# First layer of a two-layer graph kernel: x and W0 as pairs of 2-byte numbers, x scaled per node on the chip and transposed by DMA

## The chip, the core and the metric

The kernel runs on one core of a Trainium2 chip. The core has a matrix engine (TensorE, PE in the rows, with its weight loads as PEld), three engines for elementwise work (VectorE as DVE, ScalarE as ACT, GpSimd as POOL) and SyncE (SP), whose queue here issues nearly all DMA transfers. Each engine works through its own instructions in the order in which they were written, and waits on semaphores. The metric is the time of one execution on the device in microseconds (us). Three executions of the kernel before gave 2360.51, 2361.57 and 2362.04 us.

## What is computed

There are 128 graphs of 128 nodes with 512 features. For each graph, cut to what matters:

```python
# layer 0
deg = sum(adj, -1); agg = (adj @ x) / max(deg, 1e-6)
x1 = layernorm(x + relu(concat([x, agg], 2) @ W0.T))        # W0: 512 x 1024
# layer 1
H = (adj != 0); w = adj[0]                                   # first row
Dn = 1 / (H @ w);  Be = 1 / H.sum(0)
conv(v, W, b) = Dn * (H @ (Be * (H.T @ (v @ W.T)))) + b
h = layernorm(relu(conv(x1, W1, b1)), gamma, beta)           # 1024 wide
out = layernorm(x1 + conv(h, W2, b2) + x1)
```

All inputs and the output are 4-byte floats, and products are formed from pairs: each operand is split into a high part and a low part (the rest), and three products, high by high, high by low and low by high, are summed in PSUM.

## The kernel before

Graphs are worked on in pairs (even and odd), and the work of a pair is spread over several iterations. An iteration with even number i does the first layer of graphs i and i+1, the first product of the second layer (over W1, by seven block products) of the pair i-2, its layer norm and the product over W2 (`w2_high_passes`, `w2_low_passes`) of i-4 and i-5, and the last aggregation and the store of the pair i-6. What each engine does in an iteration is written out by hand in one function `iteration(i, e)` per engine, and this order decides everything; there are 64 pairs, and six iterations at either end have fewer parts.

The first layer of a graph, as the change and the prediction touch it. `load_x` brings x_pair, which the host has laid out as x beside its transpose, 512 KB per graph, into one of four slots of `x_in`. ScalarE rounds the transposed half to `xT_hi` (`xT_high`), and VectorE forms the rest `xT_lo` (`xT_low`). TensorE multiplies them with `w0_hi` and `w0_lo`: `xw_high_passes` (8 products of 128x512) and `xw_low_passes` (4) give x times the second half of W0 in the bank `xw_ps`; `l0_high_passes` (8) and `l0_low_passes` (4) give x times the first half in the bank `l0_ps`. Operands of this layer are 4-byte numbers in TensorE's reduced form (`F32R`). Then ScalarE and VectorE split `xw_ps` into `xw_hi` and `xw_lo`, and `neighbours_high` and `neighbours_low` multiply them by the transposed normalised adjacency, adding into `l0_ps`. `residual0` on VectorE adds x and writes `r0`; `stats0`, `root0`, `normalise_x1` make `x1`. `xw_high_passes` of the next graph waits for `xw_lo_done`, and its `l0_high_passes` for `r0_done`.

The second layer already uses pairs of 2-byte numbers (`F16`), whose weights are scaled by a power of two found at the start: `w1_bound` and `w2_bound` sum absolute values on ScalarE, `spread_top` puts the result on a diagonal, `spread_max` multiplies it by ones on TensorE so that each partition has all of them, and `weight_scale` takes the largest and makes a power of two of it in a chain of small VectorE instructions. Its activations z are transposed by DMA: `transpose_z` on SP's queue, after `z_complete`. Between them lie `gxB_copy`, `gxA_high` and `gxA_low` (aggregates out of `gx_ps`), `sums_high` and `sums_low` (the four sums `S`), and `product_1` to `product_7`.

At the start W0 is loaded in four pieces (`w0_loaded`) into `stage_a`. `w0_weights_high` rounds each piece to `w0_hi` as soon as it has come, and `weights_low` on VectorE makes `w0_lo`. W2 goes through the same buffer once `w0_lo` is done, and `make_v` multiplies it by beta. `warm_up` is idle TensorE work ahead of the first products.

In the rows a name has lost its buffer number, so `w_hi` is w0_hi, w1_hi or w2_hi, `l_ps` is l0_ps, `r` is r0, `x` is x1, `x_hi` is x1_hi, `hx_ps`, `hy_ps`, `hz_ps` are the banks of the seven block products, `stage_a` stands also for the buffers of the second layer's output.

Of the kernel before, what the change touches and what calls it, by code (L numbers as in the profile page):

```python
# [5 lines left out]
P = 128  # L6
# [18 lines left out]
MAX_FLOOR = 2.0 ** -100  # L25
B11, B21, B22, T1, T2, T3, T4N = range(7)
# [38 lines left out]
def two_layer_graph_kernel(nc, x_pair, adj_pair, W0T, W1T, b1, gamma_beta, W2T, b2, out):  # L65
# [12 lines left out]
    with ExitStack() as ctx:  # L78
# [7 lines left out]
        w0_hi = sb("w0_hi", [P, K0, D], F32R)  # L86
        w0_lo = sb("w0_lo", [P, K0, D], F32R)
# [4 lines left out]
        col_max = sb("col_max", [P, 2 + PIECES + KH])  # L92
        gamma_abs = sb("gamma_abs", [P, KH])
        max_diag = sb("max_diag", [P, 2, P])
        top = sb("top", [P, 2])
        top_floor = sb("top_floor", [P, 2])
        top_inv = sb("top_inv", [P, 2])
        w_scale = sb("w_scale", [P, 2])
# [15 lines left out]
        x_in = sb("x_in", [P, 4, 2 * D])  # L114
# [13 lines left out]
        xT_hi = sb("xT_hi", [P, D], F32R)  # L128
        xT_lo = sb("xT_lo", [P, D], F32R)
# [51 lines left out]
        top_ps = [hx_ps, uy_ps]  # L181


        w0_loaded = [sem(f"w0_loaded{j}") for j in range(PIECES)]
        w1_loaded = [sem(f"w1_loaded{j}") for j in range(PIECES)]
        w2_loaded = [sem(f"w2_loaded{j}") for j in range(PIECES)]
# [6 lines left out]
        w1_max_done = sem("w1_max_done")  # L193
# [14 lines left out]
        xT_hi_done, xT_lo_done, xT_used = sem("xT_hi_done"), sem("xT_lo_done"), sem("xT_used")  # L208
# [60 lines left out]
        def _(sp):  # L269
# [30 lines left out]
            def iteration(i, e):  # L300
# [18 lines left out]
                if within(i + 4, GRAPHS):  # L319
                    load_x(i + 5, 2 * (e % 2) + 1)  # L320
# [18 lines left out]
            load_x(3, 3)
# [129 lines left out]
        def _(pe):  # L469
            def hi_passes(ps, hi, w_hi, w_lo, first):  # L470

                for k in range(len(w_hi)):
                    nc.tensor.matmul(ps[:, :], hi[:, k * P:(k + 1) * P], w_hi[k], start=(first and k == 0), stop=False)  # L473
                    nc.tensor.matmul(ps[:, :], hi[:, k * P:(k + 1) * P], w_lo[k], start=False, stop=False)  # L474

            def lo_passes(ps, lo, w_hi, last):

                for k in range(len(w_hi)):
# [1185 lines left out]
```

## Time and profile before

| | |
|---|---|
| median of three executions | 2361.57 us |
| profiled execution | 2361.58 us, span 2359.5 us |
| TensorE busy | 2315.2 us, 98% of the span, 11600 instructions |
| VectorE busy | 1943.2 us, 82% |
| ScalarE busy | 1523.5 us, 65% |
| GpSimd busy | 1380.3 us, 58% |
| DMA | 193.38 MB, mean 82 GB/s; the main queue holds 31.4% of 16 engines' span |

The span is the profiled execution from its first to its last instruction; about 2 us lie around it. Matmuls are pipelined, so the durations of neighbouring ones overlap, and the time that one costs is read from the start of one to the start of the next and not from its duration. A group of lines with its busy time says what an engine does; a stretch of the timeline says who waits for whom.

### The profile page before, as it was taken

How to read it: one execution, taken by the hardware profiler on the slowest of the kernel's cores; microseconds unless marked ns; L12 is line 12 of the kernel's file. 1: busy time of each engine (PE TensorE's matmuls, PEld its weight loads, DVE VectorE, ACT ScalarE, POOL GpSimd, SP SyncE). 2: the span in 40 equal slices, each digit the busy share in tenths (PEclk: the TensorE clock that was granted, in tenths of full speed). 3: DMA queues.
4: the chain of work that ended last, by engine and by line, in shares of the span. 5: the costliest groups of instructions: out<-in, count | busy, mean ns of one | idle time of the engine just before them, and what ended most of it. 6: DMA issues, size and time to landing. Idle time of an engine off the chain costs nothing.

```text
span 2359.5 us, 43945 instructions
## 1 busy us (share of the span) xinstructions
PE 2315.2 (98%) x11600; PEld 1361.6 (58%) x11600; DVE 1943.2 (82%) x4779; ACT 1523.5 (65%) x2733; POOL 1380.3 (58%) x985
## 2 busy tenths in 40 slices
PE   7899999999999999999999999999999999999996
PEld 5465565565565565565555555555655655655652
DVE  6888888888888888888888888888888888888884
ACT  5566666666666666666666666666666666666664
POOL 3656656656556566556556556556556556566563
PEclk8999999999999999999999999999999999999998
DMA  5232332332332233233233233223323323323312
GB/s 192 56 79 72 95 81 71 89 86 72 80 92 75 76 89 81 76 85 85 77 81 89 76 77 94 76 72 98 76 72 94 81 71 95 80 71 86 76 41 63
DMA packets 328828, 193.38 MB, mean 82 GB/s; under 512 B 276720, under 2 KB 293120, under 8 KB 328640
## 3 DMA queue, kind: packets, MB, share of 16 engines
q1 hardware_dynamic: 328384, 190.90, 31.4%
q14 instruction: 170, 1.39, 0.2%
q0 software_dynamic: 256, 0.79, 0.1%
q8 instruction: 18, 0.29, 0.1%
HBM read 90.97 MB, written 33.55 MB: 53 GB/s over the span
## 4 chain that ended last, share of the span: by engine, by line
PE 94%; DVE 1%; issue 1%; ACT 0%; DMA 0%; SPq 0%; DVEq 0%; ACTq 0%
PE uy_ps L680 9%; PE uy_ps L681 9%; PE uy_ps L686 9%; PE xw_ps L473 5%; PE l_ps L473 5%; PE xw_ps L479 5%; PE l_ps L474 5%; PE xw_ps L474 5%; PE l_ps L479 5%; PE hx_ps L501 3%; PE hx_ps L502 3%; PE hx_ps L505 3%; PE hz_ps L501 2%; PE hz_ps L505 2%; PE hz_ps L502 2%; PE hy_ps L505 2%
## 5 line engine op out<-in xcount | busy, mean ns | idle before, releaser
L680 PE MATMUL uy_ps<-w_hi,zT 128*128 128x512 f16 x1024 | 391.1, 382 | 6.9 <-DVE stage_a L1379 6.9
L681 PE MATMUL uy_ps<-w_lo,zT 128*128 128x512 f16 x1024 | 389.6, 380 | 0.0
L388 POOL TENSOR_TENSOR S<-gxB 128x256 f32<-128x256 f32 x64 | 70.9, 1107 | 412.9 <-issue 391.6
L686 PE MATMUL uy_ps<-w_hi,zT 128*128 128x512 f16 x1024 | 242.6, 380 | 0.0
L811 ACT ACTIVATE z_hi<-h,mvh 128x1024 f16<-128x1024 f32 x128 | 146.2, 1142 | 130.6 <-DVE mvh L1345 103.3
L473 PE MATMUL xw_ps<-w_hi,xT_hi 128*128 128x512 f32 x512 | 220.3, 430 | 0.0
L401 POOL TENSOR_TENSOR h<-h,b_all 128x512 f32<-128x512 f32 x64 | 97.3, 1520 | 210.1 <-ACT h L924 210.1
L473 PE MATMUL l_ps<-w_hi,xT_hi 128*128 128x512 f32 x512 | 214.3, 419 | 1.8 <-DVE r L1232 1.5
L432 POOL TENSOR_SCALAR stage_a<-v_all,dn 128x512 f32<-128x512 f32 x128 | 210.6, 1645 | 0.0
L474 PE MATMUL xw_ps<-w_lo,xT_hi 128*128 128x512 f32 x512 | 202.3, 395 | 0.0
L474 PE MATMUL l_ps<-w_lo,xT_hi 128*128 128x512 f32 x512 | 202.0, 395 | 0.0
L804 ACT ACTIVATE h<-h 128x1024 f32<-128x1024 f32 x128 | 135.2, 1056 | 94.3 <-issue 90.6
L824 ACT ACTIVATE z_hi<-h,nbh,sdh 128x1024 f16<-128x1024 f32 x128 | 158.1, 1235 | 57.3 <-DVE nbh L1355 53.2
L406 POOL TENSOR_TENSOR T_diff<-T_diff,beta_rows 128x512 f32<-128x512 f32 x64 | 155.6, 2432 | 62.0 <-DVE beta_rows L1316 62.0
L431 POOL TENSOR_TENSOR stage_a<-x,b_all 128x512 f32<-128x512 f32 x128 | 163.8, 1280 | 41.2 <-DVE stage_a L1379 31.8
L418 POOL TENSOR_TENSOR h<-h,b_all 128x512 f32<-128x512 f32 x64 | 82.6, 1290 | 172.8 <-ACT h L949 172.8
L1232 DVE SCALAR_TENSOR_TENSOR r<-l_ps,x_in 128x512 f32<-128x512 f32 x128 | 88.5, 691 | 115.3 <-PE l_ps L567 111.2
L680 PEld LDWEIGHTS uy_ps<-w_hi,zT 128*128 128x128 f16 x1024 | 100.2, 98 | 141.9 <-issue 35.9
L441 POOL TENSOR_TENSOR stage_a<-stage_a,x 128x512 f32<-128x512 f32 x128 | 177.9, 1390 | 5.0
L437 POOL TENSOR_TENSOR stage_a<-stage_a 128x512 f32<-128x512 f32 x128 | 165.4, 1292 | 9.5
L479 PE MATMUL l_ps<-w_hi,xT_lo 128*128 128x512 f32 x512 | 164.6, 443 | 0.0
L1303 DVE TENSOR_TENSOR S_lo<-S,S_hi 128x1024 f16<-128x1024 f32 x64 | 78.4, 1225 | 101.8 <-issue 101.8
(203 smaller groups left out, 6726.3 us busy)
## 6 DMA issues: line engine op xcount, KB each, us to landing
x_in<-in_x_pair SPq DMA_DIRECT2D x128, 512.0 KB, 3.6
out<-stage_a SPq DMA_DIRECT2D x128, 256.0 KB, 2.3
adj_in<-in_adj_pair SPq DMA_DIRECT2D x128, 128.0 KB, 2.2
stage_a<-in_W0T SPq DMA_DIRECT2D x4, 512.0 KB, 6.7
stage_a<-in_W2T SPq DMA_DIRECT2D x4, 512.0 KB, 9.3
zT<-z_hi SPq DMA_TRANSPOSE x128, 3.3
zT<-z_lo SPq DMA_TRANSPOSE x128, 3.2
h<-in_W1T SPq DMA_DIRECT2D x2, 512.0 KB, 8.9
```

Of the source, the lines that this page charges most:

```text
L431: nc.gpsimd.tensor_tensor(base_y[:, b, :], x1[:, s, :], b2_all[:, :], ALU.add).then_inc(half_done, 1)
L432: nc.gpsimd.tensor_scalar_mul(beta_y, v_all[:, :], dn[:, p, 2:3]).then_inc(beta_done, 1)
L437: nc.gpsimd.tensor_tensor(base_y[:, b, :], base_y[:, b, :], beta_y, ALU.add).then_inc(bias_done, 1)
L441: nc.gpsimd.tensor_tensor(base_y[:, b, :], base_y[:, b, :], x1[:, s, :], ALU.add).then_inc(base_done, 1)
L473: nc.tensor.matmul(ps[:, :], hi[:, k * P:(k + 1) * P], w_hi[k], start=(first and k == 0), stop=False)
L474: nc.tensor.matmul(ps[:, :], hi[:, k * P:(k + 1) * P], w_lo[k], start=False, stop=False)
L479: done = nc.tensor.matmul(ps[:, :], lo[:, k * P:(k + 1) * P], w_hi[k], start=False, stop=(last and k == len(w_hi) - 1))
L505: done = nc.tensor.matmul(ps[:, :], lo[:, c], w1_hi[:, b, k, :], start=False, stop=(k == 1))
L680: nc.tensor.matmul(uy_ps[:, :], zT[:, s, 0, k, :], w2_hi[:, k, :], start=(k == 0), stop=False)
L681: nc.tensor.matmul(uy_ps[:, :], zT[:, s, 0, k, :], w2_lo[:, k, :], start=False, stop=False)
L686: done = nc.tensor.matmul(uy_ps[:, :], zT[:, s, 1, k, :], w2_hi[:, k, :], start=False, stop=(k == KH - 1))
L824: nc.scalar.activation(z_hi[:, :], h[:, s, :], ACT.Identity, bias=nbh[:, :], scale=sdh[:, 1:2]).then_inc(z_hi_done, 1)
```

## The change

x is loaded once, untransposed, a pair of graphs into two halves of one slot. ScalarE sums the absolute values of each partition's two rows (`sum_x`), VectorE makes a power of two of that sum in four small steps (`guard_x`, `floor_x`, `invert_x`, `scale_x`), ScalarE writes the scaled x as 2-byte `feat_hi` (`x_high`), VectorE the rest as `feat_lo` (`x_low`), both 128x1024 for the pair, and SP's queue transposes both by DMA into `xT` (`transpose_x`), one iteration ahead of TensorE. The scales are carried on: `rest_x` undoes part of them in `xw_high` and `xw_low`, `eps_x` and `keep_x` scale the layer norm's epsilon and x itself (in place), `scale_adj` the adjacency. W0 takes 2-byte pairs with one scale, found like that of W1, ahead of the first product.

The core of the diff:

```diff
-        w0_hi = sb("w0_hi", [P, K0, D], F32R)
-        w0_lo = sb("w0_lo", [P, K0, D], F32R)
+        w0_hi = sb("w0_hi", [P, K0, D], F16)
+        w0_lo = sb("w0_lo", [P, K0, D], F16)
...
+        feat_hi = sb("feat_hi", [P, 2, D], F16)
+        feat_lo = sb("feat_lo", [P, 2, D], F16)
-        xT_hi = sb("xT_hi", [P, D], F32R)
-        xT_lo = sb("xT_lo", [P, D], F32R)
+        xT = sb("xT", [P, 2, 2, 2 * KD, P], F16)
... SyncE
+            def x_complete(i):
+                sp.wait_ge(x_hi_done, i + 2)
+                sp.wait_ge(x_lo_done, i + 2)
+                if later(i, 4):
+                    sp.wait_ge(xT_used, i - 2)
...
+                if within(i + 2, GRAPHS):
+                    x_complete(i + 2)
                 if within(i + 4, GRAPHS):
                     load_adj(i + 4, e % 2)
-                    load_x(i + 4, 2 * (e % 2))
+                    load_x(i + 4, (e + 2) % 4)
+                if within(i + 2, GRAPHS):
+                    transpose_x((e + 1) % 2)
... TensorE
+            def w0_high(n, q, s, ps, first, parts_made):
+                pe.wait_ge(x_transposed[q], x_turns(n - s, q))
+                for k in range(KD):
+                    if not later(n, 1) and k % 2 == 0:
+                        pe.wait_ge(w_lo_done, parts_made + k // 2)
+                    nc.tensor.matmul(ps[:, :], xT[:, q, 0, s * KD + k, :], w0_hi[:, first + k, :], start=(k == 0), stop=False)
+                    nc.tensor.matmul(ps[:, :], xT[:, q, 0, s * KD + k, :], w0_lo[:, first + k, :], start=False, stop=False)
...
+                if is_first(i + 2):
+                    warm_up(8)
+                    spread_max(2)
+                    warm_up(8)
                 if within(i + 2, GRAPHS):
                     make_G(i + 2, 0)
                 if is_first(i + 2):
-                    warm_up(16)
+                    warm_up(12)
... ScalarE
+            def sum_x(i, b):
+                act.wait_ge(x_loaded[b], x_loads(i, b))
+                if later(i, 2):
+                    act.wait_ge(x_lo_done, i)
+                    act.wait_ge(x_transposed[(1 - b) % 2], x_turns(i - 2, (1 - b) % 2))
+                    act.wait_ge(x_guarded, i)
+                nc.scalar.activation(feat_hi[:, :, :], x_in[:, b, :, :], ACT.Abs, accum_out=x_sum[:, 0:1]).then_inc(x_summed, 2)
+            def x_high(i, b):
+                act.wait_ge(x_scaled, i + 2)
+                act.wait_ge(x_summed, i + 2)
+                nc.scalar.activation(feat_hi[:, :, :], x_in[:, b, :, :], ACT.Identity, scale=x_scales[:, b, 0:1]).then_inc(
+                    x_hi_done, 2)
...
+            def keep_x(i, b):
+                act.wait_ge(x_hi_done, i + 2)
+                act.wait_ge(x_lo_done, i + 2)
...
+                nc.scalar.activation(x_in[:, b, :, :], x_in[:, b, :, :], ACT.Identity, scale=x_scales[:, b, 1:2]).then_inc(
+                    x_kept, 2)
... ScalarE, iteration
+                if within(i + 2, GRAPHS):
+                    sum_x(i + 2, (e + 1) % 4)
+                if is_first(i + 2):
+                    w0_bound(0, 2)
                 if within(i - 4, GRAPHS):
                     relu(i - 4, 0)
...
-                    xw_high(i)
-                    xT_high(i + 1, 2 * (e % 2) + 1)
+                    xw_high(i, 0, e)
+                if within(i + 2, GRAPHS):
+                    x_high(i + 2, (e + 1) % 4)
+                if is_first(i + 2):
+                    w0_bound(2, PIECES)
+                    w0_weights_high()
                 if within(i - 4, GRAPHS):
                     z_high(i - 4, 0)
...
+                if within(i + 2, GRAPHS):
+                    rest_x(i + 2, (e + 1) % 4)
+                    eps_x(i + 2, (e + 1) % 4)
+                if within(i - 6, GRAPHS):
                     u_high(i - 5)
... VectorE
+            def x_low(i, b):
+                dve.wait_ge(x_hi_done, i + 2)
+                if later(i, 2):
+                    dve.wait_ge(x_transposed[(1 - b) % 2], x_turns(i - 2, (1 - b) % 2))
+                nc.vector.scalar_tensor_tensor(out=feat_lo[:, :, :], in0=x_in[:, b, :, :], scalar=x_scales[:, b, 0:1],
+                                               in1=feat_hi[:, :, :], op0=ALU.mult, op1=ALU.subtract).then_inc(x_lo_done, 2)
...
+            def w0_all():
+                dve.wait_ge(w0_max_done, PIECES)
+                nc.vector.reduce_max(col_max[:, 2:3], col_max[:, 3 + PIECES + KH:3 + 2 * PIECES + KH], axis=AX_X).then_inc(
+                    col_top_done, 1)
```

Where the new instructions stand is shown at three places. The first is VectorE at the start of the program, up to the scaled incidence of graph 0 for which `make_G` on TensorE waits. Before:

```order
L1126 TENSOR_SCALAR incT,count<-adj_in 128x128
L1137 TENSOR_SCALAR count<-count 128x2
L1133 COPY incT_be<-adj_in 128x2
L1110 TENSOR_SCALAR deg<-deg 128x2
L1141 RECIPROCAL count<-count 128x2
L1114 RECIPROCAL deg<-deg 128x2
L1147 TENSOR_SCALAR incT_be<-incT,count 128x128
L1406 TENSOR_TENSOR w_lo<-stage_a,w_hi 128x1024 x4
```

Now:

```order
L1328 SCALAR_TENSOR_TENSOR feat_lo<-x_in,x_scales,feat_hi 128x1024
L1555 TENSOR_REDUCE col_max<-col_max 128x1
L1531 TENSOR_SCALAR max_diag<-ident,col_max 128x128
L1536 TENSOR_REDUCE top<-gx_ps 128x1
...
L1551 TENSOR_SCALAR w_scale<-top_inv 128x1
...
L1524 SCALAR_TENSOR_TENSOR w_lo<-stage_a,w_scale,w_hi 128x1024 x4
L1223 TENSOR_SCALAR count<-count 128x2
...
L1233 TENSOR_SCALAR incT_be<-incT,count 128x128
```

The four instructions on the pieces of W0 stood behind `incT_be` and stand ahead of it now, behind the chain that finds the scale.

The second is VectorE in the loop, between the low part of the transposed adjacency and the second pair of `h` evictions. Before:

```order
L1225 TENSOR_TENSOR adjT_lo<-adj_ps,adjT_hi 128x128
L1355 SCALAR_TENSOR_TENSOR nbh<-mvh,sdh 128x1
L1204 SCALAR_TENSOR_TENSOR dn<-dsum,dcol 128x1
L1258 SCALAR_TENSOR_TENSOR x_lo<-x,x_hi 128x512
L1338 SCALAR_TENSOR_TENSOR h<-hx_ps,dn,h 128x512
L1191 TENSOR_SCALAR dn<-unscale,dcol 128x2
L1332 SCALAR_TENSOR_TENSOR h<-hz_ps,dn,h 128x512
```

Now:

```order
L1297 TENSOR_SCALAR x_sum<-x_sum 128x1
L1474 SCALAR_TENSOR_TENSOR nbh<-mvh,sdh 128x1
L1303 TENSOR_SCALAR x_sum<-x_sum 128x1
L1290 SCALAR_TENSOR_TENSOR dn<-dsum,dcol 128x1
L1377 SCALAR_TENSOR_TENSOR x_lo<-x,x_hi 128x512
L1310 RECIPROCAL x_sum<-x_sum 128x1
L1457 SCALAR_TENSOR_TENSOR h<-hx_ps,dn,h 128x512
L1322 TENSOR_SCALAR x_scales<-x_tops,x_sum 128x2
L1277 TENSOR_SCALAR dn<-unscale,dcol 128x2
L1451 SCALAR_TENSOR_TENSOR h<-hz_ps,dn,h 128x512
```

The four steps of the scale stand between older instructions; `feat_lo` follows a little later, where the first of two `xT_lo` of the iteration stood, and the second `xT_lo` is gone.

The third is ScalarE in the loop, from the high part of xw to the eviction of u. Before:

```order
L872 ACTIVATE xw_hi<-xw_ps 128x512
...
L866 ACTIVATE xT_hi<-x_in 128x512
L824 ACTIVATE z_hi<-h,nbh,sdh 128x1024
...
L852 ACTIVATE G_hi<-adj_ps 128x128
...
L829 ACTIVATE h<-h,nbh,sdh 128x1024
L880 ACTIVATE gxB<-gx_ps 128x512
L957 ACTIVATE stage_a<-stage_a,nb,sd 128x512
L836 ACTIVATE u_hi<-uy_ps 128x512
```

Now:

```order
L934 ACTIVATE xw_hi<-xw_ps,x_scales 128x512
...
L901 ACTIVATE feat_hi<-x_in,x_scales 128x1024
L852 ACTIVATE z_hi<-h,nbh,sdh 128x1024
L881 ACTIVATE G_hi<-adj_ps 128x128
...
L857 ACTIVATE h<-h,nbh,sdh 128x1024
L942 ACTIVATE gxB<-gx_ps 128x512
L1019 ACTIVATE stage_a<-stage_a,nb,sd 128x512
L909 ACTIVATE x_scales<-x_sum,w_rest 128x1
L918 ACTIVATE x_scales<-x_scales 128x1
L864 ACTIVATE u_hi<-uy_ps 128x512
```

`feat_hi`, twice as long as the `xT_hi` in whose place it stands, comes ahead of `z_hi` and `gxB`, and waits for VectorE's `x_scales`; two small instructions come ahead of `u_hi`. Besides, `sum_x` opens ScalarE's iteration and `keep_x` follows the second `adjT_high`.

## Rows read from the trace of the kernel before

**Rows 1.** Stretches, one pair of graphs: length, busy (instructions) by engine, clock, DMA share, GB/s
```profile
1201.48:1237.11 35.63, 35.63 (x184) 21.03 (x182) 30.38 (x75) 23.38 (x42) 21.40 (x16) 1.00 0.32 82
```

**Rows 2.** Timeline of TensorE in that pair: start, duration, engine, line, operation, tiles
```profile
1201.29 0.39 PE L494 MATMUL gx_ps<-G_hi,x_lo 128*128 128x128 f16 x4
...
1206.68 0.38 PE L501 MATMUL hx_ps<-w_hi,gxA_hi 128*128 128x512 f16 x1
...
1210.43 0.38 PE L501 MATMUL hz_ps<-w_hi,S_hi 128*128 128x512 f16 x1
...
1213.02 0.38 PE L680 MATMUL uy_ps<-w_hi,zT 128*128 128x512 f16 x1
...
1228.03 0.59 PE L505 MATMUL hx_ps<-w_hi,gxB_lo 128*128 128x512 f16 x2
...
1229.40 0.39 PE L680 MATMUL uy_ps<-w_hi,zT 128*128 128x512 f16 x1
...
1236.08 0.22 PE L487 MATMUL gx_ps<-G_hi,x_hi 128*128 128x128 f16 x1
```

**Rows 3.** Lines by form, VectorE: count, then busy us, mean ns, idle before
```profile
L1211 DVE TENSOR_TENSOR xT_lo<-x_in,xT_hi 128x512 fp32r<-128x512 f32 x128 | 135.8, 1061 | 0.0
...
L1408 DVE SCALAR_TENSOR_TENSOR w_lo<-h,w_scale,w_hi 128x1024 f16<-128x1024 f32 x2 | 2.6, 1278 | 0.0
```

**Rows 4.** Timeline of VectorE in the pair (in brackets: idle before, releaser)
```profile
1203.12 1.25 DVE L1137 TENSOR_SCALAR count<-count 128x2 f32<-128x2 f32 x1
...
1205.49 0.67 DVE L1266 SCALAR_TENSOR_TENSOR gxA_lo<-gx_ps,gxA_hi 128x512 f16<-128x512 f32 x1
...
1208.61 1.23 DVE L1303 TENSOR_TENSOR S_lo<-S,S_hi 128x1024 f16<-128x1024 f32 x1 [1.78 <-issue]
...
1232.15 0.28 DVE L1126 TENSOR_SCALAR_CACHE_REDUCE incT<-adj_in 128x128 f32<-128x128 f32 x1 [1.35 <-PE adj_ps L521]
...
1237.01 0.69 DVE L1232 SCALAR_TENSOR_TENSOR r<-l_ps,x_in 128x512 f32<-128x512 f32 x1 [1.23 <-PE l_ps L567]
```

**Rows 5.** Timeline of GpSimd in the pair
```profile
1203.05 1.30 POOL L437 TENSOR_TENSOR stage_a<-stage_a 128x512 f32<-128x512 f32 x1
...
1234.79 0.97 POOL L388 TENSOR_TENSOR S<-gxB 128x256 f32<-128x256 f32 x1 [6.71 <-issue]
```

**Rows 6.** Timeline of ScalarE in the pair
```profile
1206.33 1.15 ACT L811 ACTIVATE z_hi<-h,mvh 128x1024 f16<-128x1024 f32 x1 [2.46 <-DVE mvh L1345]
...
1222.63 1.06 ACT L804 ACTIVATE h<-h 128x1024 f32<-128x1024 f32 x1 [1.23 <-issue]
...
1229.64 0.63 ACT L866 ACTIVATE xT_hi<-x_in 128x512 fp32r<-128x512 f32 x1 [1.69 <-PE l_ps L479]
...
1234.06 0.60 ACT L880 ACTIVATE gxB<-gx_ps 128x512 f32<-128x512 f32 x1 [0.41 <-issue]
...
1236.28 0.60 ACT L836 ACTIVATE u_hi<-uy_ps 128x512 f16<-128x512 f32 x1 [0.92 <-PE uy_ps L686]
```

**Rows 7.** The page, section 6: DMA issues, count, median us to landing
```profile
zT<-z_hi SPq DMA_TRANSPOSE x128, 3.3
```

**Rows 8.** Timeline of the first 62 us, all engines
```profile
1.24 5.43 PE L705 MATMUL hx_ps<-ones 128*128 128x128 f32 x28 [1.24 <-POOL incT_be L356]
...
8.63 5.24 DVE L1406 TENSOR_TENSOR w_lo<-stage_a,w_hi 128x1024 fp32r<-128x1024 f32 x4 [3.49 <-ACT w_hi L965]
...
10.22 0.48 PE L473 MATMUL xw_ps<-w_hi,xT_hi 128*128 128x512 f32 x1
...
11.55 1.06 ACT L965 ACTIVATE w_hi<-stage_a 128x1024 fp32r<-128x1024 f32 x1 [0.28 <-DMA stage_a<-in_W0T]
```

**Rows 9.** Timeline of TensorE, the product over W2 in the start-up
```profile
27.62 7.03 PE L666 MATMUL hy_ps<-stage_a,beta_rows 128*128 128x512 f32 x16
```

**Rows 10.** Timeline of VectorE, two steps of a chain on one element
```profile
39.15 0.15 DVE L1421 TENSOR_SCALAR top<-top 128x1 f32<-128x1 f32 x1
39.34 0.15 DVE L1423 TENSOR_SCALAR top_floor<-top 128x1 int32<-128x1 int32 x1
```

More of the change, by code:

```diff
@@ L469, in _ @@
         def _(pe):
[L470 to L478, printed above, removed]
-                    done = nc.tensor.matmul(ps[:, :], lo[:, k * P:(k + 1) * P], w_hi[k], start=False,
-                                            stop=(last and k == len(w_hi) - 1))
-                return done
             def hi_by_G(hi, p):
@@ L535, in xw_high_passes, with w0_low @@
+            def w0_low(q, s, ps, first, last):
+                for k in range(KD):
+                    done = nc.tensor.matmul(ps[:, :], xT[:, q, 1, s * KD + k, :], w0_hi[:, first + k, :], start=False,
+                                            stop=(last and k == KD - 1))
+                return done
+            def xw_high_passes(n, q, s):
                 if later(n, 1):
                     pe.wait_ge(xw_lo_done, n)
-                pe.wait_ge(xT_hi_done, n + 1)
-                w0_high(n, xw_ps, KD, W1_AT // 2)
@@ L962, in w0_weights_high, with w0_bound @@
                 for a, j in enumerate(W0_ORDER):
+                    source, hi, _, scale = parts[a]
+                    if a == 0:
+                        act.wait_ge(w_scaled, 1)
+                        act.wait_ge(w0_max_done, PIECES)
+                    nc.scalar.activation(hi, source, ACT.Identity, scale=scale).then_inc(w_hi_done, 1)
+            def w0_bound(first, end):
+                for a in range(first, end):
                     source, hi, _, _ = parts[a]
-                    act.wait_ge(w0_loaded[j], 16)
-                    nc.scalar.activation(hi, source, ACT.Identity).then_inc(w_hi_done, 1)
+                    act.wait_ge(w0_w2_loaded[W0_ORDER[a]], 16)
+                    nc.scalar.activation(hi, source, ACT.Abs,
+                                         accum_out=col_max[:, 3 + PIECES + KH + a:4 + PIECES + KH + a]).then_inc(w0_max_done, 1)
             def w1_weights_high(first, end):
@@ L1044, in iteration @@
                     adjT_high(i + 1)
+                if within(i + 2, GRAPHS):
+                    keep_x(i + 2, (e + 1) % 4)
                 if within(i - 4, GRAPHS):
@@ new lines, in scale_x @@
+            def scale_x(i, b):
+                dve.wait_ge(x_inverted, i + 2)
+                if not later(i, 2):
+                    nc.vector.tensor_scalar_mul(x_scales[:, b, 0:1], x_sum[:, 3:4], X_TOP).then_inc(x_scaled, 2)
+                else:
+                    if later(i, 8):
+                        dve.wait_ge(x_kept, i - 6)
+                        dve.wait_ge(x_eps_done, i - 6)
+                    else:
+                        dve.wait_ge(x_tops_done, 1)
+                    nc.vector.tensor_scalar_mul(x_scales[:, b, 0:2], x_tops[:, :], x_sum[:, 3:4]).then_inc(x_scaled, 2)
```

301 lines of the change are left out of this document (175 added, 126 removed).

## The prediction

> **What bounds the kernel now.** I read the stretches first, cut to one pair of graphs in the middle of the run. The pair takes 35.63 us and TensorE is busy for all of it at a granted clock of 1.00, which is the 2.4 GHz level; VectorE is busy 30.38 us, ScalarE 23.38, GpSimd 21.40 [rows 1]. So in the loop every nanosecond that TensorE's stream loses comes off the time, as long as no other engine is late instead. The second view is TensorE's timeline in that pair, for what one product costs from start to start. The twelve 2-byte products of 128x512 between 1210.43 and 1213.02 take 2.59 us, 0.216 each. From 1228.03 to 1229.40 lie two of these and four 4-byte products over W0: 1.37 - 0.43 = 0.94, or 0.235 each. From 1201.29 to 1206.68 lie four 2-byte products of 128 columns (a quarter of 0.216 each, so 0.22), two of 512 (0.43) and twenty 4-byte ones: 5.39 - 0.65 = 4.74, or 0.237 each [rows 2]. Last I read VectorE's and ScalarE's timelines for their gaps, and the first 62 us.
>
> **The loop on TensorE.** A pair has 48 products over W0 (12 per graph and bank half). Each goes from 0.235 to 0.216: 48 x 0.019 = 0.91 us. The transpose of the adjacency that stood inside a run of 4-byte products now stands alone among 2-byte ones; half a product's difference to some 0.06 us is my estimate of the loss, so 0.85 us a pair. The first pair is not bound by TensorE, which leaves 63 pairs: **-53.5 us**. Bounds: 0.80 and 0.98 a pair (the latter with 0.237 and nothing lost), -50 and -62.
>
> **What the other engines get.** ScalarE loses two `xT_hi` of 128x512 and gains three instructions of 128x1024 (`sum_x`, `x_high`, `keep_x`) at about 1.06 each (as the relu with the same accumulation at 1222.63) and two of one element. `sum_x` stands ahead of that relu, before which ScalarE sits idle 1.23 us; `keep_x` ahead of the squares at 1206.33, idle 2.46; the two small ones ahead of `u_hi` at 1236.28, idle 0.92 [rows 6]. VectorE loses two `xT_lo` at 1.06 on average and gains `feat_lo`, for which the low part of a weight block of the same shape, 1.28, is the nearest row [rows 3], and four tiny steps at about 0.15 [rows 10]: 1.28 + 0.6 - 2.12 = -0.2 us. Its gaps of 1.35 before `incT` and 1.23 before `r` [rows 4] lie right behind the new steps and take them up. So busy times fit: VectorE about 30.2, ScalarE about 25.6, both under the new 34.8.
>
> Order matters more than sums. `x_high` stands where `xT_hi` waited 1.69 us for TensorE until 1229.64 [rows 6]; it now waits for VectorE's `scale_x`, which by the order comes behind the first of the `h` evictions, at about 1230.3. It ends near 1231.4, some 1.1 us later than `xT_hi` did, and `z_high`, `G_high`, `z_full` and `gxB_copy` are queued behind it. The last is the one that TensorE needs: `gxB` starts at 1234.06 and takes 0.60 [rows 6], and `aggregate_A_high` comes at 1236.08 [rows 2], a slack of 1.4 us. There is a gap of 0.41 ahead of `gxB`, others ahead of `G_hi`, so I expect it up to 0.5 us later, and TensorE there about 0.36 earlier: 0.5 us of slack are left. Cost nothing.
>
> Two other slacks shrink because TensorE runs faster than a chain that starts from it. `gxA_low` ends at 1206.16 and `product_1` starts at 1206.68; `S_lo` ends at 1209.84 and `product_5` starts at 1210.43 [rows 2, 4]: 0.52 and 0.59 us. Both chains start where the four products at 1201.29 end (`gxA_ready`), and TensorE gets to the two places 0.41 and 0.48 us sooner. That leaves 0.1 us each. One member of the chain is `guard_count` at 1203.12, two elements, 1.25 us [rows 4]; it starts just after GpSimd's addition at 1203.05, which ends when it ends [rows 5], while a one-element step takes 0.15 [rows 10]. GpSimd's start hangs on `gxB`, so it moves against VectorE, and this stall of 1.1 us may go or stay. I take 0.05 us a pair, **+3 us**; bounds 0 (the stall goes) and 0.3 (it stays, and the low parts come 0.3 late), 0 and +19.
>
> By the Trainium skill, page "SBUF — State Buffer", section "Who interferes with whom", VectorE and GpSimd take turns at a shared port pair that one of them holds for a whole instruction, and VectorE instructions with two SBUF inputs contend too. The 1.25 us beside GpSimd's 1.30 agree. By that rule `feat_lo`, with two SBUF inputs, could be held up by as much as one GpSimd instruction; the sum would then carry 0.3 us a pair in place of 0.05, which is the bound above.
>
> **DMA.** The two new transposes are issued from SP behind the first transposes of z, while SP's queue is idle, nearly an iteration before TensorE reads them. z's take 3.3 us to land [rows 7]; even thrice that is hidden. The loads of adj and x behind the new wait `x_complete` are needed an iteration later still. Cost nothing; if the cover were gone, 3.3 us a pair.
>
> **The start.** Before, the low parts of W0 run on VectorE from 8.63 to 13.87, the last piece is rounded at 11.55, and TensorE's first product starts at 10.22 [rows 8]. Now ScalarE must first sum: x (1.06), the pieces (four at 1.06) and x again, mostly as they arrive, done at about 13.5. The scale is a chain of some ten steps, 0.19 from start to start [rows 10]: 15.5. Four roundings at 1.06 follow, and four low parts at 1.2 behind the first of them: 21.5. By the order, count, degree and `incT_be` of graph 0 come only then (22.4), `make_G` waits for them, and twelve `warm_up` products follow it. Fourteen of them (28 records) took 5.43 us at the very start [rows 8]; TensorE will have idled five us before, so I take 3.7 for the twelve (2.6 to 4.7). First product: 26.5 instead of 10.22.
>
> Part is given back. From 10.22 to `make_v` at 27.62 [rows 8, 9] are 17.4 us, in which 48 products over W0 and their company wait for pieces and low parts. Now both operands are ready: 48 x 0.216 = 10.4, and about 2.6 (estimate) for the evictions between: `make_v` at 39.5, 12 us late. In the next iteration `x_high` waits for `scale_x` behind four low parts of W1, and holds up ScalarE's other W1 parts: 1.5 us more (0 to 5). **+13.5 us**, bounds 9 (warm clock, nothing behind `x_high`) and 19 (slow clock in the first products too, all of it).
>
> **Sum.** 2361.58 for the profiled execution (the median is 2361.57): - 53.5 + 3 + 13.5 = 2324.6, so **2325 us**. Within this case the bounds give 2361.6 - 62 + 0 + 9 = 2309 and 2361.6 - 50 + 19 + 19 = 2350; not all go one way, so its own range is 2315 to 2342.
>
> **Rivals.** (a) *A new wait in the loop eats part of it.* The two slacks of 0.1 us are overestimated and TensorE waits 0.3 to 0.5 us a pair for `gxA_lo` or `S_lo`: +19 to +31 in place of +3, 2341 to 2353. For it: the chain has no free time. Against it: ScalarE and VectorE have idled ahead of the squares and of `S_lo` (2.46 and 1.78 us [rows 4, 6]) by waiting on each other, and the stall in `guard_count` is likelier to shrink.
>
> (b) *The start is cheaper.* The low parts, not the chain, were what the first graphs waited for, and later waits in the start-up absorb half of the delay: +6, and 0.9 a pair: 2361.6 - 57 + 6 = 2311.
>
> (c) *Slower: ScalarE's queue becomes the bound through `x_high`.* If `scale_x`, two elements like `guard_count`, is caught behind GpSimd, and `x_high` with it, `gxB` comes late and TensorE waits at `aggregate_A_high`. It decides once that wait exceeds (53.5 - 13.5) / 63 = 0.63 us a pair, so once `gxB` is about 1.1 us later than I place it. With one us of wait: 2361.6 - 53.5 + 63 + 13.5 = 2385. Against it: GpSimd sits idle 6.71 us until 1234.79 [rows 5], which takes in the whole place.
>
> (d) *The change doesn't do what it says.* Spacing stays 0.235 because it comes from the place in the program, not from the operand's width; then only the start is left: 2361.6 + 13.5 = 2375, slower. The rows speak against it: 2-byte and 4-byte products of one shape, a few us apart, differ steadily. The Trainium skill, page "TensorE: Matmul & The Clock Gate", section "Weight-path perf modes — Fast Weight Load (FWL) and DoubleRow", says that the array takes one element per cell per cycle whatever its width. By that rule (d) would hold; the trace's 0.235 against 0.216 disagrees.
>
> **Chances.** Forecast 62 in 100, (a) 14, (b) 11, (c) 5, (d) 3, and 5 for something between (a) and (c) that leaves about the old time. 0.2%, or 4.7 us, is about what a measurement of this kernel tells from no change. Faster takes in the forecast, (a) and (b): 0.87; same 0.04; slower 0.09. The range reaches down to (b) and up over most of (a): 2309 to 2349.
>
> **What would show it.** Right: spacing of products over W0 at 0.216; a pair at about 34.8 us with TensorE still busy throughout; `make_v` near 39.5; no wait at `product_1`, `product_5` or `aggregate_A_high` above 0.1 us. Wrong: TensorE idle ahead of one of these three in each pair, or a pair at 35 us or more; in the start, `make_v` before 34 or after 46.

## The result and the profile after

The changed kernel takes 2344.3 us (median of four executions, 2341.4 to 2346.8) against 2361.2 for the kernel before on the same chip: a ratio of 0.9925, 95% interval 0.9912 to 0.9939. It is faster, but by 17 us where 36 were forecast: 2344.3 lies above the forecast's own range of 2315 to 2342, within the wider one of 2309 to 2349. The profiled execution has a span of 2345.0 us; these are two lines of its page (busy time by engine, the landing of x's transposes).

```profile
PE 2266.6 (97%) x11626; PEld 1121.2 (48%) x11626; DVE 2000.2 (85%) x4981; ACT 1673.8 (71%) x2997; POOL 1378.5 (59%) x986
...
xT<-feat_hi SPq DMA_TRANSPOSE x64, 4.2
```

TensorE has 49 us less to do than before, and the span is only 14.5 shorter. Its timeline at some products over W0:

```profile
660.96 0.38 PE L526 MATMUL hz_ps<-w_hi,S_lo 128*128 128x512 f16 x1
661.17 0.38 PE L551 MATMUL xw_ps<-w_hi,xT 128*128 128x512 f16 x1
661.39 0.38 PE L552 MATMUL xw_ps<-w_lo,xT 128*128 128x512 f16 x1
661.61 0.38 PE L551 MATMUL xw_ps<-w_hi,xT 128*128 128x512 f16 x1
```

The stretches, with the columns of [rows 1]; the last five are one pair each, from the start of `sum_1` (GpSimd's addition once a pair, L422 after and L388 before) to the next:

```profile
120.00:1200.00 1080.00, 1069.07 (x5530) 527.15 (x5528) 941.82 (x2362) 786.17 (x1410) 655.66 (x461) 1.00 0.37 83
1200.00:2300.00 1100.00, 1087.45 (x5625) 535.11 (x5624) 959.90 (x2377) 802.32 (x1436) 674.03 (x475) 1.00 0.37 81
...
605.40:639.70 34.30, 34.12 (x177) 16.83 (x178) 30.56 (x78) 25.61 (x47) 21.35 (x15) 1.00 0.38 85
639.70:674.17 34.47, 34.47 (x181) 17.10 (x179) 29.90 (x78) 25.98 (x47) 21.35 (x15) 1.00 0.39 84
674.17:709.68 35.51, 35.51 (x185) 17.58 (x184) 32.16 (x78) 25.50 (x47) 21.35 (x16) 1.00 0.36 82
709.68:746.42 36.74, 35.02 (x181) 17.02 (x181) 30.37 (x78) 25.22 (x47) 21.35 (x15) 1.00 0.35 80
746.42:780.81 34.39, 34.15 (x177) 16.83 (x178) 30.62 (x78) 25.58 (x47) 21.37 (x16) 1.00 0.38 84
```

The products over W0 now start 0.216 us apart, 4-byte ones no longer (0.235 in [rows 2]). But a pair, which took 35.63 us in [rows 1] one like the other, now takes 34.3 to 36.7, in a rhythm of four. Between 120 and 2300 us TensorE stands for 2180.0 - 2156.5 = 23.5 us. Its waits in the loop, and its weight loads' (what it waited for: us in all, times, longest):

```profile
PE gx_ps L508 <- ACT gxB L942: 14.9, 13, 1.4
PE hz_ps L522 <- DVE S_lo L1422: 4.5, 18, 0.4
...
PEld gx_ps L508 <- issue: 21.2, 13, 1.9
PEld hz_ps L522 <- issue: 16.8, 26, 0.9
```

So there are two new waits: at `aggregate_A_high` (L508) for `gxB`, 13 times, as often as the loop, 14 trips of four pairs, jumps back; and at `product_5` (L522) for `S_lo`, up to 0.4 us, in part of the pairs. The sum can be closed with the starts of `sum_1`, 64 in each kernel:

| kernel | first `sum_1` | first to last | last to end |
|---|---|---|---|
| before | 60.0 | 2238.9 | 60.6 |
| after | 77.7 | 2206.7 | 60.6 |
| difference | +17.7 | -32.2 | 0 |

Together that is the 14.5 us between the spans; the medians, over executions that differ by up to 5 us, lie 17 apart. The start costs 17.7 us (13.5 forecast) and the loop gives 32.2 (53.5 - 3 = 50.5 forecast). The loop is where the forecast failed.

**First wait.** ScalarE's timeline around one jump, and in its last row `x_high` in an ordinary pair:

```profile
588.58 0.71 ACT L1005 ACTIVATE h<-T_diff,dn 128x512 f32<-128x512 f32 x1
592.05 1.06 ACT L896 ACTIVATE feat_hi<-x_in 128x1024 f16<-128x1024 f32 x1 [2.76 <-issue]
...
601.03 1.15 ACT L901 ACTIVATE feat_hi<-x_in,x_scales 128x1024 f16<-128x1024 f32 x1 [3.47 <-issue]
...
604.70 0.58 ACT L942 ACTIVATE gxB<-gx_ps 128x512 f32<-128x512 f32 x1
...
1198.42 1.15 ACT L901 ACTIVATE feat_hi<-x_in,x_scales 128x1024 f16<-128x1024 f32 x1 [2.86 <-DVE x_scales L1322]
```

VectorE's timeline around the same jump:

```profile
590.07 0.73 DVE L1445 SCALAR_TENSOR_TENSOR h<-hy_ps,dn,h 128x512 f32<-128x512 f32 x1
593.30 0.35 DVE L1205 TENSOR_SCALAR adj_norm<-adj_in,deg,x_scales 128x128 f32<-128x128 f32 x1 [2.50 <-issue]
...
600.73 0.22 DVE L1322 TENSOR_SCALAR x_scales<-x_tops,x_sum 128x2 f32<-128x2 f32 x1
```

`sum_x` (L896) and `scale_adj` (L1205) are the first instructions of the body on their engines. Each engine stands 2.5 to 2.8 us there and waits for nothing that the trace shows; the loop's jump back is what lies between. Over all 13 jumps back the idle time ahead of the two is this (us in all, times, longest); VectorE's is 2.4 to 2.5 us in nine of them and 1.2 to 1.3 in four:

```profile
ACT feat_hi L896 <- issue: 34.2, 13, 2.8
DVE adj_norm L1205 <- issue: 27.0, 13, 2.5
```

After the jump shown VectorE has no gap until `scale_x` (L1322), for which `x_high` (L901) waits; `gxB` (L942) ends at 605.28, and TensorE goes on at 605.39. VectorE of the kernel before stands at its jump too:

```profile
725.86 0.29 DVE L1120 TENSOR_SCALAR adj_norm<-adj_in,deg 128x128 f32<-128x128 f32 x1 [1.90 <-issue]
```

There TensorE's work was long enough to hide it, with no wait of TensorE behind it.

**Second wait.** ScalarE's timeline in two pairs, the first without and the second with a wait at `product_5` (TensorE went on at 719.78):

```profile
680.41 1.15 ACT L839 ACTIVATE z_hi<-h,mvh 128x1024 f16<-128x1024 f32 x1 [0.90 <-DMA zT<-z_lo]
681.56 1.04 ACT L968 ACTIVATE S_hi<-S 128x1024 f16<-128x1024 f32 x1
...
716.13 1.15 ACT L839 ACTIVATE z_hi<-h,mvh 128x1024 f16<-128x1024 f32 x1 [1.96 <-DMA zT<-z_lo]
...
717.28 1.04 ACT L968 ACTIVATE S_hi<-S 128x1024 f16<-128x1024 f32 x1
```

VectorE's in the second:

```profile
718.41 1.23 DVE L1422 TENSOR_TENSOR S_lo<-S,S_hi 128x1024 f16<-128x1024 f32 x1 [2.73 <-issue]
```

`S_hi` stands on ScalarE behind `squares_h` (L839), which writes into `z_hi` and so must let z's transposes finish. Before, it was mostly VectorE's mean that released `squares_h` (103.3 of 130.6 us of idle time on the page; one such row is in [rows 6]); now it is the DMA (85.4 of 86.6). `z_low` stands behind `x_low` on VectorE: counted back from `product_1`, z's low part starts at -6.7 us (1202.56 against 1209.30) where it started at -8.4 (1198.32 against 1206.68 in [rows 2]).

**The start.** TensorE's timeline:

```profile
23.20 0.77 PE L542 MATMUL adj_ps<-incT_be,incT 128*128 128x130 f32 x2 [4.58 <-DVE incT_be L1233]
23.77 5.33 PE L729 MATMUL hx_ps<-ones 128*128 128x128 f32 x24
28.89 0.49 PE L551 MATMUL xw_ps<-w_hi,xT 128*128 128x512 f16 x1
```

GpSimd's first `sum_1`:

```profile
77.70 0.73 POOL L422 TENSOR_TENSOR S<-gxB 128x256 f32<-128x256 f32 x1 [23.28 <-DVE w_lo L1524]
```

`make_G` (L542) stands for `incT_be`, twelve warm-ups follow at a granted clock of 0.50 (from 23.77 to 28.89 us), and the first product comes at 28.89 (26.5 forecast, 10.22 in [rows 8]).

### The profile page after: what moved, and what is told of

Same layout as the page of the kernel before. It is cut to its first block and busy times, and to the rows that moved or that the text cites. A ratio compares the mean times of both kernels' runs of the same rounds, so it can differ in the third digit from the quotient of the medians.

```text
span 2345.0 us, 45327 instructions
## 1 busy us (share of the span) xinstructions
PE 2266.6 (97%) x11626; PEld 1121.2 (48%) x11626; DVE 2000.2 (85%) x4981; ACT 1673.8 (71%) x2997; POOL 1378.5 (59%) x986
## 5 line engine op out<-in xcount | busy, mean ns | idle before, releaser
L422 POOL TENSOR_TENSOR S<-gxB 128x256 f32<-128x256 f32 x64 | 98.7, 1543 | 447.5 <-issue 424.3
L901 ACT ACTIVATE feat_hi<-x_in,x_scales 128x1024 f16<-128x1024 f32 x64 | 73.5, 1149 | 192.9 <-DVE x_scales L1322 136.9
L839 ACT ACTIVATE z_hi<-h,mvh 128x1024 f16<-128x1024 f32 x128 | 146.0, 1141 | 86.6 <-DMA zT<-z_lo 85.4
L551 PE MATMUL xw_ps<-w_hi,xT 128*128 128x512 f16 x512 | 195.8, 382 | 0.0
L552 PE MATMUL xw_ps<-w_lo,xT 128*128 128x512 f16 x512 | 195.4, 382 | 0.0
L551 PE MATMUL l_ps<-w_hi,xT 128*128 128x512 f16 x512 | 194.0, 379 | 0.0
L552 PE MATMUL l_ps<-w_lo,xT 128*128 128x512 f16 x512 | 194.0, 379 | 0.0
L435 POOL TENSOR_TENSOR h<-h,b_all 128x512 f32<-128x512 f32 x64 | 109.3, 1709 | 126.0 <-ACT h L986 126.0
L452 POOL TENSOR_TENSOR h<-h,b_all 128x512 f32<-128x512 f32 x64 | 81.4, 1273 | 172.7 <-ACT h L1011 172.7
L475 POOL TENSOR_TENSOR stage_a<-stage_a,x 128x512 f32<-128x512 f32 x128 | 163.5, 1277 | 5.0
L1481 DVE TENSOR_TENSOR z_lo<-h,z_hi 128x1024 f16<-128x1024 f32 x128 | 156.4, 1222 | 2.9 <-ACT h L857 2.8
```

Of the source, the lines that this page charges most:

```text
L475: nc.gpsimd.tensor_tensor(base_y[:, b, :], base_y[:, b, :], x1[:, s, :], ALU.add).then_inc(base_done, 1)
L551: nc.tensor.matmul(ps[:, :], xT[:, q, 0, s * KD + k, :], w0_hi[:, first + k, :], start=(k == 0), stop=False)
L552: nc.tensor.matmul(ps[:, :], xT[:, q, 0, s * KD + k, :], w0_lo[:, first + k, :], start=False, stop=False)
L1481: nc.vector.tensor_tensor(z_lo[:, :], h[:, s, :], z_hi[:, :], ALU.subtract).then_inc(z_lo_done, 1)
```

## The experiments

All of them but the second edit the changed kernel. Each ratio is to the kernel before, run on the same chip; "pair" is the time from one `sum_1` to the next.

**e1, e2: a body of eight pairs.** Is it the jump? The rhythm of four could also come from the four slots of x.

```diff
-            with act.Fori(8, GRAPHS - 8, 8) as i:
-                for e in range(4):
-                    iteration(i + 2 * e if e else i, e)
+            with act.Fori(8, GRAPHS - 8, 16) as i:
+                for e in range(8):
+                    iteration(i + 2 * e if e else i, e % 4)
```

> The loop's body holds eight pairs in place of four, so that each engine jumps back 7 times in place of 14; the order of the work is unchanged. Theory 1 (the jump): at each jump back ScalarE stands 2.5 to 2.8 us and VectorE 2.4 us with nothing to wait for, x_high and then gxB_copy come late, and TensorE loses about 2.1 us a body of four pairs (140.7 against 4 x 34.65). Half the jumps give back about 15 us: 2326 to 2334 us, and TensorE's wait for gxB is seen once in eight pairs. Rival (every fourth pair is late because the four buffers of x or their loads come round, or ScalarE's queue is too full in all pairs): 2340 to 2348 us, still one wait in four pairs.

> The kernel before with a body of eight pairs. Theory 1: its engines stand at the jump too, but TensorE is never short of work there, so halving the jumps gives nothing: 2357 to 2365 us. Rival (the jump already cost TensorE time before the change): 2345 to 2355 us.

e1: 2346.3 us, 0.9929 (0.9913 to 0.9946). The time fits the rival, and yet the trace shows the theory: `gxB` is waited for once in eight pairs (6 times for 6 jumps back, 8.2 us in place of 14.9), so the slots of x are out. What half the jumps should have given is lost at other waits of TensorE: for `S_lo` 7.0 us in place of 4.5, for the scaled adjacency 2.8, and 2.3 ahead of the first product of its own body, where it did not stand before. ScalarE's and VectorE's idle time in e1 at their jumps:

```profile
ACT feat_hi L896 <- issue: 23.4, 6, 4.8
DVE adj_norm L1205 <- issue: 22.3, 6, 4.5
```

With a body twice as long the mean stand is 3.9 and 3.7 us instead of 2.6 and 2.1. My expectation had taken its length as fixed. e2: 2367.1 us, 1.0021 (1.0011 to 1.0031), just above the expected range: there is now one pair of 36.2 to 36.5 us behind each of its six jumps back. What TensorE waits for there is its own jump, ahead of the first product of its body (its weight load waits 4.8 us there in all, and `sum_1` takes 5.1 us longer from first to last than in the kernel before):

```profile
PE xw_ps L473 <- issue: 1.9, 6, 0.5
```

**e3, e4: another order around x.** `x_high` behind `gxB_copy` on ScalarE (e3); `x_low` behind `z_low` on VectorE (e4). Both leave the first pair's preparation where it was.

```diff
-                if within(i + 2, GRAPHS):
+                if is_first(i + 2):
                     x_high(i + 2, (e + 1) % 4)
...
                 if within(i - 2, GRAPHS):
                     gxB_copy(i - 2)
+                if within(i + 2, GRAPHS) and not is_first(i + 2):
+                    x_high(i + 2, (e + 1) % 4)
```
```diff
-                if within(i + 2, GRAPHS):
+                if is_first(i + 2):
                     x_low(i + 2, (e + 1) % 4)
...
                 if within(i - 4, GRAPHS):
                     z_low(i - 4, 0)
+                if within(i + 2, GRAPHS) and not is_first(i + 2):
+                    x_low(i + 2, (e + 1) % 4)
```

> The changed kernel with x_high moved on ScalarE to directly behind gxB_copy, from the third pair's preparation on. Theory 2 (ScalarE's queue is where the loop loses: x_high waits for scale_x and gxB_copy stands behind it): the waits of TensorE for gxB go, 13 of them at 1.3 to 1.9 us, and the wait of 10.5 us at 65 us in the start shortens: 2317 to 2328 us, and aggregate_A_high starts without a wait. Rival (the stall only moves: x_low on VectorE then waits for x_high, z_lo, u_lo and S_lo come late, and TensorE waits at product_5 or product_1 in all pairs): 2338 to 2355 us.

> The changed kernel with z_low ahead of x_low on VectorE. Theory 3 (product_5's waits of 0.2 to 0.4 us for S_lo come from x_low, whose 1.28 us stands ahead of z_low: z's transposes, then squares_h, sums_high and sums_low are late by as much): the waits for S_lo go, 18 of 0.4 us together about 7 us: 2334 to 2340 us, those for gxB stay. Rival (S_lo is late because of ScalarE's own queue): 2342 to 2347 us and the waits stay.

e3: 2494.3 us, 1.0561 (1.0543 to 1.0578). e4: 2386.7 us, 1.0108 (1.0092 to 1.0125). Both are slower than the kernel before, and both expectations missed. TensorE's waits in the loop of e3:

```profile
PE l_ps L551 <- DVE r L1353: 117.7, 57, 2.3
PE hz_ps L522 <- DVE S_lo L1424: 16.0, 14, 1.4
```

and of e4:

```profile
PE l_ps L551 <- DVE r L1351: 40.0, 59, 1.3
PE gx_ps L508 <- ACT gxB L942: 11.7, 13, 1.0
```

The waits that were aimed at went (`gxB` in e3, `S_lo` in e4), and a dearer one came in every pair: TensorE's second graph waits for `r`, the eviction of `l0_ps`, which stands behind `x_low` and `z_low` on VectorE. A pair takes 37.4 us in e3. So `x_low` can be held up neither by `x_high` nor by `z_low`: the way to `r` has no slack left either, and neither of these two moves of the new work pays.

**e5 to e7: the jump at another place.** The order of the work stays, and only the place in it where the loop closes moves: on ScalarE to just ahead of `x_high` (e5), on VectorE to just ahead of `sums_low` (e6), where the engines idle anyway; both in e7. The edit on ScalarE (`first_part` is what stands ahead of `x_high`):

```diff
-            with act.Fori(8, GRAPHS - 8, 8) as i:
-                for e in range(4):
-                    iteration(i + 2 * e if e else i, e)
+            first_part(8, 0)
+            with act.Fori(8, GRAPHS - 8, 8) as i:
+                for e in range(4):
+                    second_part(i + 2 * e if e else i, e)
+                    first_part(i + 2 * (e + 1), (e + 1) % 4)
+            second_part(GRAPHS - 8, 0)
...
```

> ScalarE's loop alone is cut at another place, so that its jump back stands directly ahead of x_high, where it idles 2.9 us in each pair for scale_x; the order of its work is unchanged, four pairs a body. Theory 1a (ScalarE's own stand at the jump makes gxB late): its 2.7 us is covered by that idle time, the waits for gxB go: 2318 to 2327 us. Theory 1b (VectorE's stand makes scale_x late, ScalarE's is absorbed in its wait for scale_x): 2340 to 2347 us, the waits stay at about 1.3 to 1.9 us.

> VectorE's loop alone is cut at another place, so that its jump back stands directly ahead of sums_low, where it idles 1.2 to 2.5 us in each pair for ScalarE; the order of its work is unchanged. Theory 1b (VectorE's stand of 2.4 us at the jump makes scale_x, x_high and gxB late): the waits for gxB go, 14 x 1.6 us: 2318 to 2328 us; the waits for S_lo of 0.2 to 0.4 us stay or grow by up to 0.5 us in one pair of four. Theory 1a (ScalarE's own stand): 2338 to 2347 us.

> Both loops cut at those places. Theory 1 (either jump): 2315 to 2326 us, pairs of about 34.65 us throughout, no wait for gxB over 0.3 us in the loop. Rival (the late gxB has nothing to do with the place of the jumps): 2340 to 2347 us.

e5: 2337.3 us, 0.9897 (0.9881 to 0.9914). e6: 2352.1 us, 0.9949 (0.9932 to 0.9966). e7: 2333.7 us, 0.9879 (0.9862 to 0.9895). TensorE's waits in the loop of e5:

```profile
PE gx_ps L508 <- ACT gxB L942: 7.6, 13, 1.1
PE hz_ps L522 <- DVE S_lo L1431: 3.8, 16, 0.4
```

of e6:

```profile
PE gx_ps L508 <- ACT gxB L942: 13.6, 13, 1.3
PE hz_ps L522 <- DVE S_lo L1422: 10.9, 20, 1.0
```

and of e7:

```profile
PE hz_ps L522 <- DVE S_lo L1431: 9.6, 19, 0.8
```

All three times lie outside the ranges expected: e5 and e7 between their two, e6 above both and 8 us above the changed kernel. Neither 1a nor 1b was right alone. With ScalarE's jump moved, the wait for `gxB` halves; with VectorE's moved it stays, and the one for `S_lo`, ahead of which the stand now is, lengthens; with both moved none for `gxB` is left but 0.2 us at most at a weight load, as theory 1 said, while that for `S_lo` has doubled. The traces tell more. In e5 VectorE's stand at its own jump, which was not moved, is shorter as well, 15.8 us in place of 27.0, so that e5 does not part the two stands:

```profile
DVE adj_norm L1214 <- issue: 15.8, 13, 2.2
```

In e6 ScalarE's stand reaches `scale_x` on VectorE through `relu`, whose sum VectorE's `negate_mean_h` waits for, a wait that neither the changed kernel nor e5 has in the loop:

```profile
DVE mvh L1464 <- ACT h L832: 18.7, 13, 1.7
```

So the two engines are late side by side, and in either run the stand that is left is enough to make `gxB` late.

**e8: the start.** On VectorE, W0's low parts go behind the first `scale_incidence`, and W1's scale and first low parts behind `scale_x`.

```diff
...
                     first_x_scale()
-                    weights_low(0, W1_AT)
...
                 if within(i + 2, GRAPHS):
                     scale_incidence(i + 2, 0)
+                if is_first(i + 2):
+                    weights_low(0, W1_AT)
```

> Two moves on VectorE that only the start sees: W0's low parts (weights_low of 0 to W1_AT, 4.87 us) go behind the first scale_incidence, which make_G waits for, and W1's scale and first four low parts go behind scale_x of the third pair, which x_high waits for. Theory 4 (the start's loss over the forecast is VectorE's queue: the first product waits at 28.9 us behind make_G and the warm-ups, and gxB at 76 us behind x_high): 3 to 5 us less at the first product and 4 to 6 us less at 76 us: 2333 to 2338 us. Rival (the time returns at the next wait, for W1's low parts or the slow clock): 2341 to 2347 us.

2337.7 us, 0.9902 (0.9886 to 0.9919): 6.6 us better than the changed kernel, as expected. TensorE:

```profile
18.66 2.84 PE L729 MATMUL hx_ps<-ones 128*128 128x128 f32 x24
21.33 0.38 PE L551 MATMUL xw_ps<-w_hi,xT 128*128 128x512 f16 x1
```

The first product comes 7.6 us earlier (3 to 5 expected), of which 2.5 are the same twelve warm-ups at a granted clock of 1.00, and the first `sum_1` starts at 70.4, 7.3 earlier. The second move adds nothing to that: TensorE's wait for `gxB` in the start falls from 10.5 to 3.8 us, but in e8 too `sum_1` is released by `w_lo`, since the buffer S still holds a block of W1 (the same release stands in the row at 77.70).

**e9: `sums_high` ahead of `squares_h`.**

```diff
+                if within(i - 2, GRAPHS):
+                    sums_high(i - 2)
                 if within(i - 4, GRAPHS):
                     squares_h(i - 3, 1)
                 if within(i - 2, GRAPHS):
-                    sums_high(i - 2)
                     scale_e1(i - 2, 2 * ((e + 3) % 4))
```

> The changed kernel with sums_high ahead of squares_h on ScalarE in the second half of an iteration. Theory 3b (S_lo is late because S_hi stands behind squares_h, which waits about 1 us for z's transposes to land, and those stand behind x_low on VectorE): S_hi and S_lo come about 1.2 us earlier, product_5's waits for S_lo go: 2334 to 2340 us; the waits for gxB stay. Rival (product_5 is late for another reason, or squares_h, moved back, makes something else late): 2342 to 2350 us.

2324.8 us, 0.9843 (0.9827 to 0.9859): below the expected range, and 20 us better than the changed kernel, from one call moved. TensorE waits for `S_lo` no more, and its wait for `gxB` shrinks to this (and that of its weight loads from 21.2 us to 10.0):

```profile
PE gx_ps L508 <- ACT gxB L942: 3.2, 9, 0.5
```

**e10 to e12: no jump, and all of it together.** In e10 the loops are written out; e11 is e7, e8 and e9 in one; e12 is e8 and e9 without a loop.

```diff
-            for i in range(-4, 8, 2):
-                iteration(i, i // 2 % 4)
-            with act.Fori(8, GRAPHS - 8, 8) as i:
...
-            for i in range(GRAPHS - 8, GRAPHS + 8, 2):
+            for i in range(-4, GRAPHS + 8, 2):
                 iteration(i, i // 2 % 4)
```

> The changed kernel with no loop at all: the iterations of the 14 bodies are written out on every engine, in the same order. Theory 1 (what makes gxB late is the engines' stand at the jump): no stand, no wait for gxB over 0.3 us after the start, bodies of 138.6 to 139.5 us: 2318 to 2332 us. Rival (the engines stand for their instructions, and straight code makes them stand elsewhere and more often): 2340 us or more, with idle time without a releaser spread over the pairs.

> All edits that remove a wait together: both loops cut where the engine idles, W0's and W1's low parts moved in the start, sums_high ahead of squares_h. If the costs add: 2333.7 less 6.6 for the start less 5 to 12 for S_lo: 2313 to 2323 us. If VectorE's stand at its jump, now ahead of sums_low, is no longer covered because sums_low's own wait is shorter: 2323 to 2330 us, one wait for S_lo in four pairs.

> The start's two moves and sums_high ahead of squares_h, with no loop. If the jump and S_lo are all that TensorE waits for in the loop: pairs of 34.65 us or less throughout, 2308 to 2318 us. If straight code costs its own stands: 2330 us or more.

e10: 2332.3 us, 0.9879 (0.9863 to 0.9896). e11: 2331.6 us, 0.9870 (0.9853 to 0.9886). e12: 2311.4 us, **0.9785** (0.9769 to 0.9802), the fastest. e10 ends 0.3 us above theory 1's range and e12 within the first of its two; e11 lies above both of its own. TensorE's waits in the loop of e10:

```profile
PE hz_ps L512 <- DVE S_lo L1402: 3.9, 10, 0.7
...
PEld gx_ps L498 <- ACT gxB L927: 0.5, 3, 0.2
```

those of e11:

```profile
PE hz_ps L522 <- DVE S_lo L1432: 17.7, 13, 1.7
```

and stretches of e12, about a pair each:

```profile
626.80:661.50 34.70, 34.70 (x182) 17.25 (x181) 29.61 (x78) 25.66 (x47) 20.95 (x15) 1.00 0.38 85
661.50:696.20 34.70, 34.70 (x182) 17.25 (x181) 29.62 (x78) 25.69 (x47) 20.93 (x16) 1.00 0.36 84
```

Without a jump the wait for `gxB` is gone, with nothing else moved. In e11 the edits do not add: `sums_low` comes early enough that VectorE's idle time ahead of it, 1.2 us and more, is gone, and the jump put there is now in the way, 13 times. In e12 a pair takes 34.3 to 35.0 us from the second to the last but three, 34.67 on average, and TensorE does not stand in these stretches.

## Why the prediction was off

**What held.** 0.216 us from product to product, and the pair that follows: e12's 34.67 is 0.96 under before, where I took 0.85 and bounds of 0.80 and 0.98. In e12 `sum_1` spans 2180.9 us, 58.0 less than before, against a forecast of 53.5 with bounds of 50 and 62. Case (d) is out, and with it what I made of the rule of the Trainium skill, page "TensorE: Matmul & The Clock Gate", section "Weight-path perf modes — Fast Weight Load (FWL) and DoubleRow", that the width changes nothing here. What it changes is open: the load of a 4-byte weight took 188 ns on average before and that of a 2-byte one takes 98, and no run parts this from the array's own work. The new transposes of x take 4.2 us to land and nothing waits for them.

**What failed: the new waits in the loop, +3 us with bounds of 0 and +19 for `gxA_lo` and `S_lo`, and nothing for `gxB`.** Measured by e12, which has hardly any, they are 2206.7 - 2180.9 = 25.8 us, outside the bounds. Two readings of slack are wrong.

- For `product_5` I followed `S_lo` back to the end of `gx_ps`'s products and left 0.1 us. The chain that ends last is another: `x_low`, `z_low`, z's transposes, `squares_h`, `S_hi`, `S_lo`. I had read the 1.78 and 2.46 us of idle time ahead of `S_lo` and the squares as mutual waiting, and had put "cost nothing" under the DMA because I looked at x's transposes; z's, which VectorE's new 1.28 us sent off later, were not in the sum. e9 prices this at 2206.7 - 2188.7 = 18.0 us, 0.29 a pair, with the jumps in place; without them, from e10 to e12, it is 2191.4 - 2180.9 = 10.5. That is rival (a), by a chain that it did not name. `gxA_lo` at `product_1` never waited.
- For `gxB` at `aggregate_A_high` I found 0.5 us of slack, "cost nothing", in one pair from the middle of a trip. There it holds. Once in four pairs the jump comes just ahead of the new chain on both engines. e10 prices this at 2206.7 - 2191.4 = 15.3 us; with `S_lo` cured, from e9 to e12, it is 2188.7 - 2180.9 = 7.8. It is rival (c) in its place (`x_high` holds up `gxB`) but not in its cause: `scale_x` takes 0.22 us in every pair, so GpSimd did not catch it, and the jump made it late.

(The two moves of e8, which are in e12, gave 2.0 us of the loop by themselves, 2206.7 - 2204.7.) The higher price of each sums to 33.3 against 25.8 together, so some 7.5 us are shared. The traces show one place: in e9, with the same body, the stands at the jumps are shorter, 24.0 us in all for 34.2 on ScalarE and 21.2 for 27.0 on VectorE (1.8 at most), and the longest wait for `gxB` is 0.5 us for 1.4. Why they are shorter is not shown.

The whole is then -58.0 + 25.8 + 17.7 = -14.5 us, where the forecast had -53.5 + 3 + 13.5 = -37. It was luck that the gain on the products came out 4.5 us above the forecast; without it the time would have missed by that much more.

**The start, 17.7 for 13.5.** The mis-sized terms are small: `make_G` at 23.2 where 22.4 stood, the warm-ups 5.3 us for 3.7 (beyond the 4.7 allowed), then 14.6 us to `make_v` at 43.47 for 13. The term's largest part, the chain of sums, scale and roundings, was right. The 1.5 us for `x_high` behind W1's low parts was right in place and TensorE did wait there, but e8 shows that it did not set the time.

Of the signs that I gave, the spacing of 0.216 us came true and a TensorE busy throughout did not; "a pair at 35 us or more", a sign of being wrong, came true on average (2206.7 / 63 = 35.03).

## What to carry to other kernels

When the bound engine is made faster, the slack of every other chain shrinks by what it gains, and a chain is as long as its last-ending branch: follow each operand of the bound engine back through waits for buffers and transposes too, not only through its data. Read slack over a whole trip of the loop and not in one pair, since the trip's end is a place of its own; a stand there that costs nothing under a slow bound comes out once the bound gets faster. And move an instruction only after looking at what is queued behind it: two moves that took away the wait they aimed at cost 42 and 150 us through another.

## What the runs showed of the hardware

An engine's jump back costs idle time, and more of it with a longer body: on average 2.6 us on ScalarE and 2.1 on VectorE for four pairs (184 and 308 records on them), 3.9 and 3.7 for eight, none in straight code. It is no fixed price either: with the same body of four pairs it was 1.8 and 1.6 in e9, and 1.2 on VectorE in e5, where only ScalarE's jump had moved. TensorE stands at its own jump, 0.5 us at most, only with a body of eight (e1, e2); there one of the two queues that load instructions moves 109 and 108 packets, where the changed kernel has 19, the kernel before 18 and e10 97. Straight code cost nothing that the traces show: in e10 the idle time at these places is gone, although the two queues together moved 242 packets in place of the changed kernel's 204 (and 268 in e1). The Trainium skill, page "Runtime: NRT & Kernel Launch", section "Instruction fetch mechanics", says that fetching runs ahead only in sequence and that a taken jump to a place outside the two blocks held has to fetch first, so that unrolling is preferred. The stand and e10 agree with it; why the stand differs so much between runs with the same body is not shown.

Twelve warm-ups took 5.33 us in the changed kernel and 2.84 in e8. They follow TensorE's idle stretches of 6.1 and 4.6 us in the one and of 6.3 alone in the other, and the granted clock while they run is 0.50 in the one, the lower level of 1.2 GHz, and 1.00 in the other.
